# Expert rows of a group stored by partition instead of by tile

### What does this kernel compute?

```python
    x = L0_attn_X
    xn = _layernorm(x, axis=-1)
    s = _L0_attn_ref(xn, ...)
    g = _silu(_L0_ffn_ref(xn, ...))
    x = x + s * g
    xn = _layernorm(x, axis=-1)
    s = _L1_attn_ref(xn, ...)
    g = _silu(_L1_ffn_ref(xn, ...))
    x = x + s * g
    return x

def _L0_ffn_ref(...):              # the experts, as far as they matter here
    topk_weights, topk_indices = jax.lax.top_k(router_logits, k=TOP_K)
    sorted_tokens = x_flat[sorted_token_idx]
    ff_gate = jax.lax.ragged_dot(sorted_tokens, we_gate, group_sizes)
    ff_up = jax.lax.ragged_dot(sorted_tokens, we_up, group_sizes)
    ff_out = jax.lax.ragged_dot(jax.nn.silu(ff_gate) * ff_up, we_down, group_sizes)
    ff_out = ff_out * sorted_weights[:, None]
    output_flat = jnp.zeros_like(x_flat).at[sorted_token_idx].add(ff_out)
```

### What was edited?

Row r of a group (r = 128 t + p before, t the tile and p the partition) now lies at 4 p + t. A group's load then reads 2112 bytes per partition in one piece, and its store writes 2048. The scatter and the gather are to find the rows there, so five integer instructions on VectorE (and, shift-and, and, or, or) turn the places of each batch before GpSimd is released, for both layers.

```diff
+        place_p = sb("place_p", [P, K1 * NT], I32)
+        place_t = sb("place_t", [P, K1 * NT], I32)
...
+        rows_of_group = lambda v, g: v[g * GRP * P:(g + 1) * GRP * P, :].rearrange("(p t) d -> p t d", t=GRP)
...
-                        sp.dma_start(xe[n % XE][:], rows_in[layer][h][g * GRP * P:(g + 1) * GRP * P, :]
-                                     .rearrange("(t p) d -> p t d", p=P)).then_inc(e_in[n % XE], 16)
+                        sp.dma_start(xe[n % XE][:], rows_of_group(rows_in[layer][h], g)).then_inc(e_in[n % XE], 16)
...
-                        act.dma_start(rows_out[layer][h][g * GRP * P:(g + 1) * GRP * P, :].rearrange("(t p) d -> p t d", p=P),
+                        act.dma_start(rows_of_group(rows_out[layer][h], g),
                                       ye[:, k % YE, :].rearrange("p (t d) -> p t d", d=D)).then_inc(e_out[k % YE], 16)
...
+                place = slots[layer][b]
                 if layer == 0:
-                    nc.vector.tensor_copy(slots[0][b][:], slot[:, 0:k * NT]).then_inc(r_slot[0], 1)
+                    link(nc.vector.tensor_copy(place[:], slot[:, 0:k * NT]))
                 else:
                     link(nc.vector.tensor_scalar(over[:], slot[:], DROP, None, ALU.is_ge))
-                    link(nc.vector.scalar_tensor_tensor(slots[1][b][:], over[:], -DROP, slot[:], ALU.mult, ALU.add))
+                    link(nc.vector.scalar_tensor_tensor(place[:], over[:], -DROP, slot[:], ALU.mult, ALU.add))
+
+                bits = nc.vector.tensor_scalar
+                to_p, to_t = place_p[:, 0:k * NT], place_t[:, 0:k * NT]
+                link(bits(to_p, place[:], P - 1, 2, ALU.bitwise_and, ALU.logical_shift_left))
+                link(bits(to_t, place[:], 7, GRP - 1, ALU.logical_shift_right, ALU.bitwise_and))
+                link(bits(place[:], place[:], -GRP * P, None, ALU.bitwise_and))
+                link(tt(to_p, to_p, to_t, ALU.bitwise_or))
+                last = tt(place[:], place[:], to_p, ALU.bitwise_or)
+                if layer == 0:
+                    last.then_inc(r_slot[0], 1)
+                else:
+                    link(last)
                     link(nc.vector.tensor_scalar(over[:], over[:], -1.0, 1.0, ALU.mult, ALU.add))
```

### What did one profiled run look like?

One profiled execution on the slowest core, in us unless ns is written; L12 is line 12 of the kernel. 1 busy time (PEld: TensorE's weight loads), 2 busy tenths in 40 slices (PEclk: granted clock), 3 DMA queues, 4 the chain that ended last, 5 costly groups with the idle time before them and its releaser, 6 DMA issues.

```text
span 1866.3 us, 33368 instructions
## 1 busy us (share of the span) xinstructions
PE 1648.3 (88%) x11440; PEld 1448.5 (78%) x11440; DVE 1111.9 (60%) x2756; ACT 962.6 (52%) x1685; POOL 1049.3 (56%) x918
## 2 busy tenths in 40 slices
PE   6999998998998899998887798999959789989967
PEld 4777777776787688888767787898958779889866
DVE  4555754554676687555646656957635455656635
ACT  3555552365664545345635545556635356656634
POOL 0000770187486058757780018777788888888860
PEclk9999998999998999999888998999979999999989
DMA  4433446636242102684346665222159964353430
GB/s 135 168 119 119 155 132 183 195 87 188 86 134 75 57 32 87 165 183 99 100 126 201 179 179 109 55 69 89 63 113 249 224 133 79 57 112 46 79 52 12
DMA packets 245841, 220.47 MB, mean 118 GB/s; under 512 B 20784, under 2 KB 215728, under 8 KB 245680
## 3 DMA queue, kind: packets, MB, share of 16 engines
q0 software_dynamic: 64128, 63.75, 16.7%
q1 hardware_dynamic: 95632, 87.47, 15.9%
q10 hardware_dynamic: 85920, 67.12, 11.3%
HBM read 102.38 MB, written 115.88 MB: 117 GB/s over the span
## 4 chain that ended last, share of the span: by engine, by line
PE 40%; POOL 32%; DVE 10%; issue 10%; DMA 4%; ACT 3%; ACTq 0%; SPq 0%; POOLq 0%; DVEq 0%
POOL yk L607 22%; POOL rows_in L566 9%; PE psum L1534 5%; PE psum L1545 5%; PE psum L1638 5%; PE psum L1767 3%; PE psum L1596 2%; PE psum L1662 2%; PE psum L1757 2%; PE psum L1627 2%; PE psum L1704 2%; PE psum L1793 1%; DMA xe<-rows_in 1%; PE psum L1746 1%; PE psum L1786 1%
## 5 line engine op out<-in xcount | busy, mean ns | idle before, releaser
L607 POOL DMA_INDIRECT yk<-rows_out,slots x384 | 583.0, 1518 | 225.1 <-issue 115.8
L566 POOL DMA_INDIRECT rows_in<-sc,slots x384 | 403.5, 1051 | 118.0 <-issue 88.4
L907 ACT ACTIVATE qT<-psum 128x512 f32<-128x512 f32 x256 | 140.1, 594 | 144.5 <-PE psum L1757 139.8
L1401 DVE TENSOR_TENSOR v<-psum,causal 128x512 f32<-128x512 f32 x128 | 87.7, 690 | 203.9 <-PE psum L1767 203.9
L869 ACT COPY xT<-psum 128x512 f32<-128x512 f32 x256 | 144.7, 592 | 103.6 <-PE psum L1748 97.3
L1757 PE MATMUL psum<-ident,xT 128*128 128x128 f32 x1024 | 142.5, 285 | 62.5 <-ACT qT L907 62.3
L1746 PE MATMUL psum<-w_hi,x_hi 128*128 128x512 f32 x384 | 171.6, 447 | 16.1 <-DVE x_lo L1377 9.8
L1757 PEld LDWEIGHTS psum<-ident,xT 128*128 128x128 f32 x1024 | 121.9, 146 | 78.2 <-issue 71.4
L1638 PE MATMUL psum<-gu,xeT 128*128 x928 | 160.9, 319 | 0.0
L1748 PE MATMUL psum<-w_hi,x_lo 128*128 128x512 f32 x384 | 155.1, 404 | 0.0
L773 ACT COPY xeT<-psum 128x512 f32<-128x512 f32 x116 | 67.9, 585 | 167.8 <-PE psum L1627 167.4
(11 more groups left out here) (182 smaller groups left out, 3415.5 us busy)
## 6 DMA issues: line engine op xcount, KB each, us to landing
xe<-rows_in SPq DMA_DIRECT2D x116, 264.0 KB, 3.6
rows_out<-ye ACTq DMA_DIRECT2D x116, 256.0 KB
rows_in<-gu SPq DMA_DIRECT2D x44, 480.0 KB
sc<-d_xn POOLq DMA_DIRECT2D x32, 256.0 KB, 3.3
rows_in<-sc,slots POOLq DMA_INDIRECT x384
yk<-rows_out,slots POOLq DMA_INDIRECT x384, 3.5
rows_in<-gu SPq DMA_DIRECT2D x11, 432.0 KB, 6.1
xa<-L_attn_X SPq DMA_DIRECT2D x8, 512.0 KB, 5.0
```

The source lines that it names most:

```text
L566: nc.gpsimd.indirect_dma_start(rows_in[layer][part_h], bass.IndirectOffsetOnAxis(ap=slots[layer][b][:, j:j + 1], axis=0), sc[at][:, t, :], ...
L607: nc.gpsimd.indirect_dma_start(back_place(layer, b)[:, t, :], None, rows_out[layer][part_of(b)], bass.IndirectOffsetOnAxis(ap=slots[layer] ...
L907: nc.scalar.activation(dst[:, h * BANK:(h + 1) * BANK], bank[2 + j % 2], ACT.Silu).then_inc(t_tT, 1)
```

### How long did it take before?

| what | before |
|---|---|
| median of three runs | 1866.33 us |
| the profiled execution's own time | 1868.15 us |
| its span in the profile | 1866.3 us |
| busy: TensorE, VectorE, ScalarE, GpSimd | 1648.3, 1111.9, 962.6, 1049.3 us |
| share of the chain that ended last | PE 40%, POOL 32%, DVE 10%, issue 10%, DMA 4%, ACT 3% |
| gather instructions (L607) on GpSimd | 384, 583.0 us busy, mean 1518 ns |
| scatter instructions (L566) on GpSimd | 384, 403.5 us busy, mean 1051 ns |
| load of one group, issue to landing | 264 KB, median 3.6 us |
| DMA packets, all | 245841, 215728 of them under 2 KB |

### What was expected?

TensorE's stages were taken to bound the kernel up to about 1108 us, GpSimd's gathers almost to the end. Terms 5 + 1 - 1 - 1 gave 4 us less; with more to win in loads, it said 1861 us, between 1848 and 1869.

### Did it help?

The edit hardly moved the run time (+0.47%).

The changed kernel took 1877.19 us, the median of six runs (1874.54 to 1881.68), beside 1869.58 us of the kernel before in its six runs. The ratio is 1.0047 with a 95% interval of 1.0029 to 1.0065: slower by about half a per cent, or 7.6 us. The profiled execution took 1874.54 us, with a span of 1872.7 us.

A forecast was written before the change was run, and what follows sets the result against it.

The forecast's parts named there:

- most of the rest falls in retention, where TensorE leads, and costs perhaps 1 us in all: Added VectorE instructions after the first batch: mostly in retention, costing perhaps 1 us in all before 1108 us.
- The size of one turn: Five added VectorE instructions per batch: 0.2 us each with its wait, so 1.0 us a batch.
- the attention, for which 1.0 us was forecast: First batch's added instructions delay GpSimd's first scatter, and with it the first mixture stage, by 1.0 us.
- The gain: Mixture stages: 5 us from the first layer-1 stage's loads and store, plus 1 us from the two layer-0 stages.
- a third, 6.5 us: Four group loads, first layer-1 mixture stage: pieces four times as long save a third, about 6.5 us; 5 us counted with the store.
- The comparison that carried this: Basis for shorter loads: a 256 KB store in 2 KB pieces lands in 2.1 us, a group load in median 3.6 us.
- The two layer-0 mixture stages were put at 1 us together: Layer-0 mixture stages wait less for loads; their first loads give 1 us together.
- how it reaches the end: Gains before 1108 us reach the end nearly whole through GpSimd's gathers; gains in the last mixture stage do not.
- The stated way to slower: Loads held by bytes, nothing saved; TensorE delayed 1.0 us for eight batches, about 1874 us; slower by over 0.2%: chance 0.16.

### Why was the prediction wrong?

The kernel became slower, 1877.19 us beside 1869.58 us (ratio 1.0047, 1.0029 to 1.0065), because five small VectorE instructions for each of 16 batches (a turn for each batch) delay TensorE where it waits for VectorE, and because its clock falls behind the longer waits. With these instructions alone, in the old layout, the kernel took 1884.15 us against 1869.23 us; with the new layout alone it took 1860.23 us. So the layout gains 9.0 us, the instructions cost 14.9 us alone and 17.0 us on top of the layout (the spread of the runs doesn't separate the two), and the cost wins. The prediction was 1861 us, and 1869 us at most.

**The step that failed** was "most of the rest falls in retention, where TensorE leads, and costs perhaps 1 us in all". The size of one turn was about right, 1.0 us forecast and 0.93 to 1.35 us in the trace. Its place was judged by the stage instead of by the spot. TensorE leads on the whole, but the places are computed in the few chunks (like pieces of a retention's work) that give VectorE the most to do: three batches and a table in the first chunk of retention 0, with no idle time on VectorE between. There TensorE already waited 0.5 us for VectorE, so further time on VectorE lengthened that wait: it became 3.8 us. With the twelve turns of the retentions left out the wait was 0.5 us again, and the kernel took 1866.58 us in place of 1877.19 us. In retention 1 TensorE's waits grew from 5.9 to 8.8 us over four turns.

The same holds for the attention, for which 1.0 us was forecast, by way of GpSimd's first scatter. GpSimd's scatters did set the start of the first mixture stage before, and the turns delayed them by about the 1 us forecast. But TensorE's path through the attention was only some 0.8 us shorter, and it lost more: its wait grew from 0.6 to 3.7 us, the attention ended 3.8 us later, and the mixture stage's first load went out 3.0 us later behind it. Four turns cost 6.4 us by the medians.

**What the prediction left out** is that a longer wait also costs clock. Behind the wait of 3.81 us the granted clock was 0.53 where it had been 1.00, near the 1.2 GHz level; a projection matmul took 0.63 us in place of 0.39, and the stretch 1.6 us more. In retention 0 the sum is 3.3 us of wait and 1.6 us of slow clock, 4.9 us, and over that chunk the kernel falls from 2.8 to 7.7 us behind the one before. The fourth batch, placed where VectorE has idle time, added nothing.

**The gain** was forecast as 6 us and measured as 9.0 us with the layout alone, so this term was too small, and its parts were wrong. The four loads on the chain of waits in the first layer-1 mixture stage fell from 19.55 to 17.31 us in the changed kernel, 2.2 us where a third, 6.5 us, was taken. The comparison that carried this was a store of 256 KB in 2 KB pieces that lands in 2.1 us against the loads' 3.6 us; it compared a store with a load, and the loads' median only went from 3.6 to 3.5 us. The Trainium skill, "DMA: Bandwidth & Descriptors", section "Anatomy of one DMA — SWDGE (gpsimd) path", fits a transfer by about 2.0 us and its bytes at 436 GB/s, with no term for pieces; for 264 KB that is an estimate of 2.6 us, and the shortest load took 2.7 us before and 2.6 after, though the page's fit is for the other kind of queue. The two layer-0 mixture stages were put at 1 us together, for their first loads, a figure that no row carried; the first of them alone gave 3.1 us in the changed kernel and 2.3 us with the layout alone, since a store on the chain at its end landed in 5.37 us in place of 8.37 us. Another 3.5 us were won back in retention 2, where no mixture stage runs: the same matmuls took 71.5 us at a granted clock of 0.95 in place of 75.0 us at 0.91. Whether the layout brings that about stays open.

**Right** was how it reaches the end. GpSimd's gathers start when the first layer-1 mixture stage has stored its last group, 6.7 us later than before, and the last retention ends 6.4 us later. In the last mixture stage TensorE's work went from 6.6 us late to 1.9 us early, 8.5 us, and nothing of it arrived: in retention 6 the shift was back at 6.05 us, with ScalarE waiting 19.1 us for a gather and TensorE 16.1 us for ScalarE. The stated way to slower had TensorE delayed by 1.0 us for eight batches and loads that save nothing, which gives 1874 us. It named the right mechanism, but it came that close to 1877.19 us by luck: the cost was twice its 8 us, and a gain of 9.0 us offset the rest.

**Could it have been read beforehand?** In the main. The timeline of VectorE before the change has no idle time in the chunk where three batches are placed, and the waits of TensorE there name VectorE's `ret`. Sixteen turns of 1.05 us are 16.8 us; taken as fully on the path and set against the forecast gain of 6 us that gives a loss of 10.8 us. The measured loss is 7.6 us. That the 16.8 us come so near the measured 14.9 and 17.0 us is in part luck: the fourth turn in retention 0 and the last four, which fall behind 1108 us, cost nothing in the traces, and the slow clock added time that no turn holds.

### What carries over to other kernels?

An engine that is idle 40% of the span may have no idle time at all at the one spot where instructions are added: read its timeline there, and ask which engine already waits for it. If there is such a wait, added time can pass into the result whole, and here the clock of the waiting engine was lost on top. Where VectorE had idle time behind it, the same turn cost nothing. Work that makes transfers neater is therefore better put there, or into instructions that are there already; whether that keeps the 9.0 us here wasn't tried.

### What did the runs show of the hardware?

- The turn's cost goes mostly by the number of instructions. The integer instructions on 16 elements per partition took 175 to 212 ns in the mean and those on 32 elements 188 to 252 ns, so twice the elements cost less than twice. The Trainium skill, "VectorE: DVE Perf Modes", section "The TRN2 errata — SBUF-src ops pay a fixed extra latency per instruction", gives (N + 151) / 0.96 ns for an fp32 addition of two tensors, measured at 512 and 2048 elements; the estimate for 16 elements is 174 ns, and the trace has 176 and 180 ns for the integer ones.
- Pieces of 2 KB in place of 512 bytes lowered the share of time in which the DMA engines were busy in the first layer-1 mixture stage from 0.68 to 0.60, yet the loads' median landing only from 3.6 to 3.5 us, less than kernels of one layout differ among themselves (3.3 to 3.6 us with loads in four pieces). What did fall is single transfers on the chain of waits: the last store of the first layer-0 mixture stage took over 8.2 us in the three kernels with stores in four pieces and under 5.5 us in the four with stores in one.
- A single wait of 3.81 us on TensorE (0.51 us before) was followed by a stretch at a granted clock of 0.53, which added half of the wait's own growth again (1.6 on 3.3 us).
